# Scores of the first tile straight from float32 strips, with weights and bulk loads moved to later steps

### What does this kernel compute?

```python
def _L0_xattn_ref(q, k, v, gamma):          # q = layernorm(x), k = v = ctx; 16 x 64 x 256; 8 heads of 8 rows
    qk = jnp.einsum('bhdq,bhdl->bhql', qh, kh) * scale
    sm = jax.nn.softmax(qk, axis=-1)
    ret = jnp.einsum('bhql,bhdl->bhdq', sm, vh)
    return gamma * ret.reshape(B, Dv, Lq)
def _L0_ffn_ref(x, w_gate, w_up, w_down, ln_weight):   # bit_linear: 8-bit activations, ternary weights
    h = jax.nn.silu(bit_linear(x, w_gate)) * bit_linear(x, w_up)
    h = rms_norm(h, ln_weight)
    return bit_linear(h, w_down)
x = x + _L0_xattn_ref(_layernorm(x), ctx_2048, ctx_2048, gamma)
x = x + _L0_ffn_ref(_layernorm(x), w_gate, w_up, w_down, ln_weight)
```

### What does the change do?

A of tile 0 no longer reads the stacks. It multiplies x-hat in float32 with float32 copies of the context in which, by a mask, one head of each strip of 32 rows is left; two heads of different strips are issued side by side, into four PSUM banks up to head 11. B of tile 0 waits for all of tile 0's stack. The heads of a group are taken in the order 0, 2, 1, 3. Tile 0's stack is loaded whole, tile 1's split and stores come ahead of the loop, and tile 1's k loads are issued by ScalarE at step 14. ScalarE issues the context's first load and the first four row transfers of maxima. Clears of the stacks of tiles 1 and 2 move into the loop, tile 2's to GpSimd. The remaining rows of x and ctx are loaded from SyncE's queue, and the weights' loads, sums, rounding and transposes come later.

```diff
-ACT_W, ACT_LATE, ACT_W_DOWN = -4, 29, 32
+SP_W, SP_LNW = (-1, 38, 39), 37
+ACT_LOAD_K, ACT_SENDS = 14, 4
+FOUR_BANKS = 12
+CLEARS, POOL_CLEAR = (4, 12), 30
+ORDER = (0, 2, 1, 3)
-ACT_WS, PE_W, DVE_W, POOL_WQ, DVE_WQ = (-8, 22, 44), (3, 26, 46), (3, 26, 46), (22, 28, 54), (25, 34, 58)
-WB = {28: 0, 32: 1, 36: 2, 40: 3, 60: 4, 62: 5}
+ACT_WS, PE_W, DVE_W, POOL_WQ, DVE_WQ = (48, 66, 78), (51, 69, 81), (51, 69, 81), (54, 70, 86), (58, 75, 90)
+WB = {60: 0, 62: 1, 76: 2, 80: 3, 94: 4, 98: 5}
...
-    return t, i, HALF * (i // HALF) + 2 * (i % GROUP) + (i % HALF) // GROUP
+    return t, i, HALF * (i // HALF) + 2 * ORDER[i % GROUP] + (i % HALF) // GROUP
+def b_units(m):
+    b = (m - 1) // 2 - LAG
+    return (b,) if m % 2 and 0 <= b < N else ()
...
+        in_strip = sb("in_strip", [P, BH])
+        mask = sb("mask", [P, GROUP])
+        masked = w_sb[:, 2, 0:GROUP * L].rearrange("p (j l) -> p j l", j=GROUP)
+        xhat0 = w_sb[:, 2, GROUP * L:(GROUP + 1) * L]
...
+        def a_bank(n):
+            return psB[1] if n < FOUR_BANKS and n % 4 == 3 else psA[n % 4 if n < FOUR_BANKS else n % A_BANKS]
+        def mask_ctx(eng, j):
+            return eng.tensor_scalar(masked[:, j, :], c_sb[:, 0, :], mask[:, j:j + 1], 0.0, ALU.mult, ALU.add)
+        def send_rows(eng, k):
+            t, half = divmod(k, 2)
+            eng.wait_ge(s_mtsb, k + 1)
+            eng.dma_start(q_stack[A_ROWS:A_ROWS + PARTS, t % NBUF, half * HALF:(half + 1) * HALF, :]
+                          .rearrange("c b (q l) -> c (b q) l", q=QT), mt[:, k % 2, :]).then_inc(s_mrow[half], DMA)
...  SyncE, ahead of its loop:
+            for t in range(2):
+                for c in range(PARTS):
+                    sp.wait_ge((s_p1, s_p2, s_p3)[c], 2 * t + 2)
+                    store(sp, t, 1, c)
+                if t == 0:
+                    load_q(sp, 0)
             sp.wait_ge(s_rows, 1)
             load_ones(sp, 0)
+            load_q(sp, 1)
+            load_ones(sp, 1)
+            sp.dma_start(x_sb[:, EARLY:T, :], ...).then_inc(s_x[EARLY], DMA)
+            sp.dma_start(c_sb[:, EARLY:T, :], ...).then_inc(s_c[EARLY], DMA)
...  SyncE, in its loop:
+                if m in SP_W:
+                    k = SP_W.index(m)
+                    if k == 2:
+                        sp.wait_ge(s_a, BH)
+                    load_w(sp, k)
...  PE:
+                if not after and 0 <= n < BH and n % 2 == 0:
+                    if n == 0:
+                        pe.wait_ge(s_xhat, 1)
+                        pe.wait_ge(s_masked, 1)
+                    elif n < HALF:
+                        pe.wait_ge(s_masked2, n // 2)
+                    if n >= 4:
+                        pe.wait_ge(s_red, n - 2 if n + 1 < BH - 1 else n - 1)
+                    for qt in range(QT):
+                        for u in (n, n + 1):
+                            bh = unit(u)[2]
+                            rows = slice(bh // GROUP * GROUP * DH, (bh // GROUP + 1) * GROUP * DH)
+                            mm = pe.matmul(a_bank(u)[:, qt * L:(qt + 1) * L], xhat0[rows, qt * P:(qt + 1) * P],
+                                           masked[rows, bh % GROUP, :], start=True, stop=True)
+                            if qt == QT - 1:
+                                mm.then_inc(s_a, 1)
+                if not after and BH <= n < N:
...
-                    if n == 0:
-                        pe.wait_ge(s_first, 2 * PARTS * DMA)
-                    elif i == (0 if t else HALF):
+                    if i == 0:
                         pe.wait_ge(s_stack[t % NBUF], 2 * PARTS * DMA * (t // NBUF + 1))
...
-            pe.wait_ge(s_wT, len(WB) - len(WB_ON_DVE))     # all weights, ahead of the first gate matmul
-            pe.wait_ge(s_wTd, len(WB_ON_DVE))
+            pe.wait_ge(*w_copied(2))                       # w_gate and w_up; w_down's copies ahead of the down matmuls
+            pe.wait_ge(*w_copied(3))
...  ScalarE, ahead of its loop:
+            act.dma_start(c_sb[:, 0, :], ctx_rows[0]).then_inc(s_c[0], DMA)
-            load_w(act, 0)
...
+            act.activation(k_parts[:, 1, 0, :], c_sb[:, 1, :], ACT.Copy).then_inc(s_p1, 1)
+            store(act, 1, 0, 0)
+            load_k(act, 0)
...  ScalarE, in its loop:
+                if m == ACT_LOAD_K:
+                    load_k(act, 1)
...
+                    if k < ACT_SENDS:
+                        send_rows(act, k)
...  VectorE:
+            clear_rows(dve, 0, k_stack)
+            link(dve.tensor_reduce(in_strip[:, :], ident[:, :].rearrange("p (s d) -> p s d", d=DH), AX.X, ALU.max))
+            dve.tensor_reduce(mask[:, :], in_strip[:, :].rearrange("p (s j) -> p j s", j=GROUP), AX.X,
+                              ALU.max).then_inc(s_mask, 1)
...
+            mask_ctx(dve, 0).then_inc(s_masked, 1)
             dve.wait_ge(s_rstd, 1)
-            dve.tensor_scalar(xhat[:, 0, :], x_sb[:, 0, :], mv[:, 0, 0:1], rstd[:, 0:1],
+            dve.tensor_scalar(xhat0, x_sb[:, 0, :], mv[:, 0, 0:1], rstd[:, 0:1],
...
+                if m in CLEARS:
+                    dve.wait_ge(s_clear, 2)
+                    clear_rows(dve, *((1, k_stack), (1, q_stack))[CLEARS.index(m)])
...  GpSimd:
+            clear_rows(pool, 0, q_stack)
+            mask_ctx(pool, ORDER[1]).then_inc(s_masked2, 1)
...
+            mask_ctx(pool, 1).then_inc(s_masked2, 1)
+            mask_ctx(pool, 3).then_inc(s_masked2, 1)
...
+                if m == POOL_CLEAR:
+                    pool.wait_ge(s_clear, 4)
+                    clear_rows(pool, 2, k_stack, q_stack)
```

More of the change, by code:

```diff
@@ L60 @@
 SP_STORE, SP_LOAD, SP_OUT = -43, -27, 119
-ACT_W, ACT_LATE, ACT_W_DOWN = -4, 29, 32
+SP_W, SP_LNW = (-1, 38, 39), 37
+ACT_LOAD_K, ACT_SENDS = 14, 4
 EARLY = 3
-SP_LNW = 37
-ACT_WS, PE_W, DVE_W, POOL_WQ, DVE_WQ = (-8, 22, 44), (3, 26, 46), (3, 26, 46), (22, 28, 54), (25, 34, 58)
-WB = {28: 0, 32: 1, 36: 2, 40: 3, 60: 4, 62: 5}
+FOUR_BANKS = 12
[3 more added lines that the diff above has]
+WB = {60: 0, 62: 1, 76: 2, 80: 3, 94: 4, 98: 5}
 WB_ON_DVE = (3, 5)
-POOL_INIT, DVE_STATS = 46, 45
+POOL_INIT, DVE_STATS = 48, 47
 BANK_CTX, BANK_M, BANK_OTR, BANK_RET, BANK_ATR, BANK_HTR0, BANK_HTR1, BANK_DOWN, BANK_W = 1, 1, 0, 0, 1, 0, 1, 0, 0
@@ L94, in unit, with pv_groups @@
     t, i = divmod(n, BH)
-    return t, i, HALF * (i // HALF) + 2 * (i % GROUP) + (i % HALF) // GROUP
+    return t, i, HALF * (i // HALF) + 2 * ORDER[i % GROUP] + (i % HALF) // GROUP
+def b_units(m):
+    b = (m - 1) // 2 - LAG
+    return (b,) if m % 2 and 0 <= b < N else ()
+def pv_groups(m):
+    g, last = divmod((m - 1) // 2 - LAG - PV_LAG + 1, GROUP)
+    return (g - 1,) if m % 2 and last == 0 and 0 <= g - 1 < N // GROUP else ()
 def build(nc, x, ctx_in, gamma, w_gate, w_up, w_down, ln_weight, out):
@@ L216, in build @@
         s_stack = [sem(f"stack_loaded{i}") for i in range(NBUF)]
-        s_first = sem("first_heads_loaded")
+        s_mask = sem("mask_made")
+        s_masked = sem("ctx_masked_dve")
+        s_masked2 = sem("ctx_masked_pool")
         s_a = sem("a_scores")
@@ L294, in w_copied, with xhat_of @@
             return (s_wTd, on_dve) if k in WB_ON_DVE else (s_wT, k + 1 - on_dve)
+        def xhat_of(t):
+            return xhat[:, t % 2, :] if t else xhat0
+        def a_bank(n):
[7 more added lines that the diff above has]
+                          .rearrange("c b (q l) -> c (b q) l", q=QT), mt[:, k % 2, :]).then_inc(s_mrow[half], DMA)
         def store(eng, t, k, c):
@@ L303, in first_rest @@
             eng.wait_ge(s_p1, 2 * t + k + 1)
-            eng.tensor_tensor(rest[:, k, :], (c_sb[:, t, :], xhat[:, t % 2, :])[k], (k_parts, q_parts)[k][:, t % 2, 0, :],
+            eng.tensor_tensor(rest[:, k, :], (c_sb[:, t, :], xhat_of(t))[k], (k_parts, q_parts)[k][:, t % 2, 0, :],
                               ALU.subtract).then_inc(s_r1, 1)
@@ L323, in weigh, with clear_rows @@
             eng.tensor_tensor(hw[:, half], h[:, half], lnw[:, half], ALU.mult).then_inc(s_hw, 1)
-        def clear_rows(eng, t):
-            for stack in (k_stack, q_stack):
+        def clear_rows(eng, t, *stacks):
+            for stack in stacks:
                 eng.memset(stack[:, t].rearrange("p b l -> p (b l)").bitcast(F32), 0.0).then_inc(s_clear, 1)
         def load_k(eng, t):
-            if 0 < t < NBUF:
+            if t < NBUF:
                 eng.wait_ge(s_clear, 2 * (t + 1))
@@ L341, in load_q @@
         def load_q(eng, t):
+            if t < NBUF:
+                eng.wait_ge(s_clear, 2 * (t + 1))
             eng.wait_ge(s_qst[t % 2], PARTS * DMA * (t // 2 + 1))
@@ L347, in load_q @@
                               rows).then_inc(s_stack[t % NBUF], DMA)
[L349 to L361, removed]
         def load_w(eng, k):
@@ L376, in _ @@
             for t in range(EARLY):
-                sp.dma_start(c_sb[:, t, :], ctx_rows[t]).then_inc(s_c[t], DMA)
+                if t:
+                    sp.dma_start(c_sb[:, t, :], ctx_rows[t]).then_inc(s_c[t], DMA)
```

(119 more changed lines are left out.)

### What did one profiled run look like?

How to read it: one execution, slowest core, us unless ns; L and a number is a source line. 1 busy time by engine, 2 the same in 40 slices (tenths; PEclk the granted TensorE clock), 3 DMA queues, 4 the chain that set the end, 5 groups by cost and what they waited for, 6 DMA issues and landing times.

```text
span 210.6 us, 4307 instructions
## 1 busy us (share of the span) xinstructions
PE 156.8 (74%) x1374; PEld 90.5 (43%) x1382; DVE 158.3 (75%) x288; ACT 134.6 (64%) x270; POOL 114.8 (55%) x290
## 2 busy tenths in 40 slices
PE   0003846929799698998989898899989977953864
PEld 0002335615455345654555464556446534422322
DVE  5778974574869599879978997998898893364381
ACT  4106255755677786788688778869777786862331
POOL 4038367028313678658676865875386266276140
PEclk9999975885999999999999999999999999997595
DMA  5935863975213430522243052315000000000000
GB/s 153 268 108 173 247 218 89 387 216 159 52 28 96 134 77 2 185 73 74 68 162 80 28 166 79 89 38 191 27 1 5 29 2 7 25 0 3 25 0 25
DMA packets 15707, 19.95 MB, mean 95 GB/s; under 512 B 2597, under 2 KB 14005, under 8 KB 14677
## 3 DMA queue, kind: packets, MB, share of 16 engines
q1 hardware_dynamic: 11397, 14.43, 22.9%
q10 hardware_dynamic: 4288, 5.24, 7.8%
HBM read 15.20 MB, written 4.19 MB: 92 GB/s over the span
## 4 chain that ended last, share of the span: by engine, by line
PE 27%; POOL 26%; DMA 12%; issue 12%; DVE 9%; ACT 6%; SPq 5%; ACTq 1%; POOLq 1%; DVEq 0%
PE psO L480 6%; POOL hw L323 5%; PE psB L464 5%; DMA w_sb<-in_L_ffn_w_down_dram 5%; PE psA L450 5%; POOL hq L1034 4%; DMA q_stack<-mt 3%; PE psG L586 3%; DVE h L869 3%; PE psG L549 3%; DVE gu L858 2%; ACT th L690 2%; SPq L360 2%; DMA k_scratch<-k_parts 2%; POOL hrms L1017 2%
## 5 line engine op out<-in xcount | busy, mean ns | idle before, releaser
L779 DVE TENSOR_REDUCE mneg<-psA 128x2 f32<-128x512 f32 x128 | 82.3, 679 | 12.4 <-PE psA L450 11.9
L620 ACT ACTIVATE probs<-psB 128x512 f32<-128x512 f32 x128 | 73.1, 596 | 18.4 <-PE psB L464 17.8
L450 PE MATMUL psA<-k_stack,q_stack 120*128 120x256 bf16 x256 | 52.4, 294 | 17.4 <-DMA q_stack<-q_scratch 17.4
L464 PE MATMUL psB<-q_stack,k_stack 128*128 128x256 bf16 x256 | 50.2, 281 | 5.3 <-DMA q_stack<-mt 3.4
L450 PEld LDWEIGHTS psA<-k_stack,q_stack 120*128 120x128 bf16 x256 | 22.8, 104 | 31.9 <-issue 24.7
L480 PE MATMUL psO<-probs,vt 128*32 128x256 f32 x512 | 35.1, 393 | 1.0 <-ACT probs L620 1.0
L464 PEld LDWEIGHTS psB<-q_stack,k_stack 128*128 128x128 bf16 x256 | 22.9, 101 | 18.0 <-ACT probs L620 5.8
L323 POOL TENSOR_TENSOR hw<-h,lnw 128x512 f32<-128x512 f32 x15 | 19.2, 1280 | 19.7 <-DVE h L869 12.0
L480 PEld LDWEIGHTS psO<-probs,vt 128*32 128x32 f32 x512 | 13.5, 110 | 13.8 <-issue 6.8
L858 DVE SCALAR_TENSOR_TENSOR gu<-th,psG 128x512 f32<-128x512 f32 x15 | 10.3, 688 | 9.2 <-ACT th L690 9.2
L690 ACT ACTIVATE th<-psG,tscale 128x512 f32<-128x512 f32 x15 | 10.3, 689 | 6.6 <-PE psG L549 6.6
(11 more groups left out here) (138 smaller groups left out, 257.5 us busy)
## 6 DMA issues: line engine op xcount, KB each, us to landing
k_stack<-k_scratch SPq DMA_DIRECT2D x21, 192.0 KB
q_stack<-q_scratch SPq DMA_DIRECT2D x21, 192.0 KB
q_scratch<-q_parts SPq DMA_DIRECT2D x24, 64.0 KB, 2.2
k_scratch<-k_parts SPq DMA_DIRECT2D x21, 64.0 KB, 2.1
w_sb<-in_L_ffn_w_gate_dram ACTq DMA_DIRECT2D x1, 1024.0 KB, 6.4
w_sb<-in_L_ffn_w_up_dram ACTq DMA_DIRECT2D x1, 1024.0 KB, 6.3
w_sb<-in_L_ffn_w_down_dram ACTq DMA_DIRECT2D x1, 1024.0 KB, 9.7
out_dram<-y_sb SPq DMA_DIRECT2D x8, 128.0 KB, 1.8
```

Source lines behind the costliest of these rows:

```text
L450: mm = pe.matmul(psA[n % A_BANKS][:, qt * L:(qt + 1) * L], q_stack[0:A_ROWS, t % NBUF, bh, qt * P:(qt + 1) * P], k_stack[0:A_ROWS, t % NBU ...
L464: mm = pe.matmul(psB[b % 2][:, lt * L:(lt + 1) * L], k_stack[:, t % NBUF, bh, lt * P:(lt + 1) * P], q_stack[:, t % NBUF, bh, :], start=Tru ...
L620: act.activation(probs[:, b % RING, :], psB[b % 2][:, :], ACT.Exp, scale=SCALE).then_inc(s_exp, 1)
L779: dve.tensor_reduce(mneg[:, k % MBUF, QT * (bh % HALF):QT * (bh % HALF + 1)], psA[n % A_BANKS][:, :].rearrange("p (q l) -> p q l", q=QT), ...
```

### How fast was the old version?

| | us |
|---|---|
| median of 3 runs (lowest to highest) | 212.44 (212.18 to 213.44) |
| the profiled execution: its time / its span | 212.44 / 210.6 |
| PE, DVE, ACT, POOL busy | 156.8, 158.3, 134.6, 114.8 |
| first A matmul (tile 0) begins | 17.37 |
| first B matmul begins | 33.52 |
| granted TensorE clock, 17.3 to 33.5 / 33.5 to 47.8 / 47.8 to 66.5 / 66.5 to 85.3 | 0.85 / 0.74 / 0.87 / 1.00 |
| DMA share in 0 to 17.3 / 17.3 to 33.5 / 33.5 to 47.8 | 0.60 / 0.69 / 0.76 |

### What was predicted before the run?

The prediction took a serial start to bound the kernel until the first B matmul, then a period of 18.8 us a tile with engines handing work round in order. Sum: 212.4 - 8.5 + 0.5 = 204.4 us, 198.5 to 210 in 8 of 10 cases.

### What happened to the run time?

Slower: a run takes 3.4% more time than it did.

The changed kernel took 219.13 us (218.53 to 221.01, 4 runs) against 212.31 us of before (210.47 to 213.44); the ratio is 1.0345, with a 95% interval of 1.0248 to 1.0442. It is slower. Medians are taken over all runs and ratios over the fast ones, so a ratio can differ by some tenths of a per cent from the quotient of the medians.

What follows compares the result with a forecast made beforehand.

Steps and rivals of the forecast that it cites:

- new stalls of the old size, up to 2 us more: First B to first gate matmul: about 5.5 us of stalls already there, new ones that size, up to 2 us more.
- the next period, which the prediction counted as steady: After the first steady tile: seven periods of 18.8 us a tile and the tail stay as they are.
- The gain at the front: Start to first B matmul: B starts at 24 to 26 instead of 33.52 us, a gain of 7.5 to 9.5 us.
- The row maxima of the first eight heads: Tile 0's start: VectorE's eight reductions of about 0.63 us and two clears of 1.76 us end near 17.5 us.
- The two terms behind them: Between maxima and first B: split, transpose and copy about 2.1 us, then the row transfer 4.5 to 6.5 us.
- the only limit of A: Tile 0's scores: PE can start A near 6 us, and VectorE becomes the limit.
- A began: Start of tile 0: PE can start A near 6 us, where the first A matmul began at 17.37 us.
- the shift of the first steady tile: Whole kernel: the end moves by this shift, as seven periods and the tail stay as they are.
- The way to the other side: In the loop: weight work fully serial, some 14 us less about 4, ending near 214 us; slower by over 1% 0.08.

### Why was the prediction wrong?

**The main cause.** The sums, rounding, limits, transposes and copies of the three weights were moved from steps in which the engines mostly waited anyway to steps 48 to 98, in which every engine is part of the loop. With those late steps as the only change the old kernel took 222.24 us instead of 212.69. Leaving the weight work out gave 12.0 us in the changed kernel (219.13 to 207.10 us) and 4.2 us in the kernel before (212.69 to 208.46 us): 7.8 us more for the same work, as much as the whole loss of 6.8 us, with an interval of some 2.3 us on each of the two. The rest of the change brought next to nothing: without weight work the two kernels were 1.4 us apart, and without weight work and weight loads 0.5 us (200.05 and 200.59 us).

**The step that failed most: "new stalls of the old size, up to 2 us more".** The sum had 0.5 us for it: between the first B matmul (B makes the transposed scores) and the first gate matmul (where the feed-forward of tile 0 begins) the kernel before already lost 5.5 us against the steady pace, and the new stalls were to be of that size. Measured, that stretch grew from 39.05 us (33.52 to 72.57) to 48.52 us (27.29 to 75.81), and the next period, which the prediction counted as steady, from 18.76 us to 21.81 us. That is 12.5 us instead of 0.5. With the weight work left out, the changed kernel took 40.66 us and 18.77 us for the two, so 10.9 us of its time there are weight work. The term was taken over from the size of the old stalls, with no chain of the late work behind it; but each engine runs its program in order, so a sum of 1.9 us on ScalarE stands ahead of the exponentials, the exponentials hold PE's two score banks, and PE, in its own order, waits for the mean or the limit before it may go on. Sum, mean, rounding, limit, transpose and copy are a chain through ScalarE, PE, GpSimd, VectorE, PE and ScalarE again, and the loop's engines stood in it one after the other. Between 36.4 and 97.6 us PE waited 6.3 us for sums, 3.9 us for limits and 1.3 us for a copy of weights, 11.5 us in all, against 1.5 us in the same steps before. Of the 11.5 us, 2.8 us passed before the first sum began, since ScalarE stood at x-hat of tile 3, which the early front had reached ahead of its statistics.

**The lower clock was moved, not added.** After PE's wait of 4.9 us for the first sum, the granted clock was 0.81 in 36.4 to 54.4 us and 0.77 in 54.4 to 75.8 us, part of the time at the lower of its two levels (1.2 GHz; 1.00 is 2.4 GHz); the kernel before had 0.88 in 50.1 to 61.0 us and 1.00 in 61.0 to 72.6 us, for the same steps. The sixteen output matmuls of a group took 1.07 us at 31.96, 35.41 and 52.55 us and 1.94, 1.93 and 1.78 us at 45.30, 59.96 and 67.91 us. But the kernel before had its low stretch earlier, 0.85 in 17.3 to 33.5 us and 0.74 in 33.5 to 47.8 us, and over the whole span the two profiled executions had 0.933 before and 0.934 after. The clock's share in the loss was not tried by itself.

The windows of the changed kernel, in which PEclk is the granted clock:

```profile
core 0: us, PE busy (x) PEld busy (x) DVE busy (x) ACT busy (x) POOL busy (x), PEclk, DMA share, GB/s
27.30:36.40 9.10, 8.69 (x69) 4.81 (x69) 5.77 (x11) 6.05 (x12) 0.47 (x3) 1.00 0.77 241
36.40:54.40 18.00, 11.21 (x91) 6.04 (x87) 8.21 (x20) 9.29 (x19) 8.55 (x18) 0.81 0.73 234
54.40:75.80 21.40, 15.24 (x108) 8.62 (x109) 11.63 (x25) 13.79 (x26) 9.25 (x19) 0.77 0.15 50
75.80:97.60 21.80, 18.27 (x182) 11.01 (x180) 18.48 (x32) 16.19 (x33) 13.76 (x35) 0.99 0.25 74
```

In the second window, which begins where the front is 13.7 us ahead (the transpose of tile 1's values, at 36.41 instead of 50.09 us), PE is busy for only 11.21 of 18.00 us.

**The gain at the front: right in direction, too large, and credited to the wrong cause.** The prediction let B start at 24 to 26 us, 7.5 to 9.5 us earlier; it started at 27.29 us, 6.2 us earlier. The row maxima of the first eight heads, which B needs, were not late: their last reduction ended at 16.96 us, where 17.5 us had been forecast.

```profile
16.29 0.67 DVE L840 TENSOR_REDUCE mneg<-psB 128x2 f32<-128x512 f32 x1
...
17.93 0.22 POOL L1048 TENSOR_TENSOR m_parts<-mrest,m_parts 128x16 bf16<-128x16 f32 x1
...
20.00 0.30 PE L543 MATMUL psU<-ident_b,m_parts 128*48 128x128 bf16 x1 [0.91 <-ACT vt L782]
```

The two terms behind them were too small. Split, transpose and copy took 3.7 us instead of 2.1, from 16.96 us to the transfer's issue at 20.64 us: GpSimd had done the split at 18.15 us, but PE was at further scores until 19.1 us and then waited for ScalarE's copy of the values, since ScalarE, in its own order, had stood at tile 1's k loads until a store of k parts had landed at 17.35 us. And first B came 6.65 us after that issue, where 4.5 to 6.5 us had been allowed; the maxima are the last issued of the data that it waits for. Nor was VectorE the only limit of A, the scores: a pair of float32 heads took PE 2.08 us against 1.28 us of reductions, and behind the third last pair the two engines took turns.

And the gain wasn't that of the float32 scores: with neither weight work nor weight loads the old front started B at 28.68 us and the new one at 27.40 us, and the kernels took 200.59 and 200.05 us. The old front's late B was in good part the maxima's transfer beside the weights' loads: without weight work, it took 6.50 us from issue to first B with the loads (34.11 us) and 3.02 us without them (28.68 us). Moving the loads later moved this wait: in the changed kernel without weight work PE waited 10.2 us in three places for maxima, and 1.9 us once the loads were gone. In that kernel with the loads, of the maxima that ScalarE's queue sent at 40.95 us, B could use none until 47.95 us, while two weights issued by SyncE at 40.34 and 40.82 us were under way (10.3 and 12.3 us from issue to landing). That DMAs of different issuing engines interleave on the same engines is what the Trainium skill states ("DMA: Bandwidth & Descriptors", section "Issuing engines are not separate DMA queues"); the trace agrees: the slow transfer and the loads beside it were issued by different engines.

**What held.** A began at 5.70 us, where near 6 had been said, and the maxima of the first eight heads came on time. The end did move by the shift of the first steady tile: tile 1's gate matmul was 6.3 us late and the span 6.9 us longer, and the period behind it was 18.76 us as before. The way to the other side, weight work serial with the loop, was named with 14 us less 4 us; the pricing of it was near (12.0 us less 4.2 us), but it was given as unlikely and set against a gain of 8.5 us, where the front by itself gave 1.4 us, so that it ended at 214 us instead of 219.

**Not the cause, or not settled.** Putting the weight work and its loads early again, as far as the loads allowed, took the changed kernel to 214.03 us (ratio to before 1.0066, 1.0023 to 1.0108): most of the loss, not a gain, since w_up's sum then waited 2.37 us for its load and ScalarE 4.31 us for x-hat. Earlier statistics alone removed the x-hat wait of 3.77 us and took the changed kernel to 217.44 us, a ratio of 1.030, which the intervals don't tell from the change's 1.0345. So x-hat as a cause of its own stays open; it is a small one at most.

### What carries over to other kernels?

Work that is done once is cheap where the engines wait anyway and dear inside a loop whose engines pass work round in order; price it by the chain that it makes through the engines, not by busy time and slack. Before a start-up path is rebuilt, ask whether the wait that ended it was the path or a small transfer beside bulk loads: take the loads away, and see whether the wait stays. And carry a lead through the steps behind it, since a front that is 13.7 us ahead reaches steps whose data and loads aren't there yet.

### What did the runs show of the hardware that was not expected?

Two float32 matmuls on different strips of 32 rows ran side by side; their records start 0.01 us apart:

```profile
7.99 0.63 PE L485 MATMUL psA<-w_sb 32*128 32x256 f32 x1
...
8.00 0.63 PE L485 MATMUL psB<-w_sb 32*128 32x256 f32 x1
```

That is what the Trainium skill states of small matmuls on different tiles of the array ("TensorE: Matmul & The Clock Gate", section "Part 3: Packing small matmuls — row/col tiling"), and the trace agrees.

Still a pair of heads, four matmuls of 256 columns in the program and eight records, took 2.08 us. The bf16 matmuls right behind, from 28.1 us on, show records of 0.63 us as well, and 0.38 us from 33 us on, though the granted clock reads 1.00 for all of 27.3 to 36.4 us; so the rows do not settle at which level of the clock the float32 scores ran.
